# Graph convolution on one core: GpSimd's row gathers written out in one line, without index copies, with a wait ahead of every third quad instead of every second

## The chip, the cores and the metric

The kernel runs on one core of one Trainium2 chip. The metric is device time in microseconds; lower is better. Before the change the median of three runs is 4136.45 us (4135.78 to 4138.47).

## What is computed

A message-passing layer over a graph of N = 12,500 nodes and E = 400,000 edges, sorted by destination, then a residual and a layer norm. Float32 throughout. Per node there are 64 scalars and 32 vectors of three components (160 numbers). Cut to what matters:

```python
h_s = s @ lin1_ws * a * _inv(S_IN)                      # node table, 64 scalars
h_v = einsum('nci,cd->ndi', v, lin1_wv) * a * _inv(V_IN) # and 32 x 3 vectors
hid = silu(edge_scalars @ fc_w1 * _inv(R))
w1, w2, w3, w4, w5 = split(hid @ fc_w2 * _inv(FC_HID))   # per edge
es, ev = h_s[edge_src], h_v[edge_src]                    # the gather: 160 floats per edge
m = products of w1..w5, es, ev and the edge's 4 attributes
agg = segment_sum(m, edge_dst)
pre = node @ sc + agg @ lin2
out = layernorm(x + gated(pre))
```

## The kernel before

**Tiles, quads and rounds.** The edges are padded to 3128 tiles of 128. Four tiles (QT) are a quad; there are 782 quads. Eight quads (RING) are a round: 97 full rounds (ROUNDS) and a rest of six quads (REST). A first block (`setup_block`) builds the node table `h_table` in DRAM and loads the edge columns, `src_cols` (`m.src`, 128 x 3128 int32, the source node of each edge) among them. It is over at about 100 us. The second block (`edge_block`) does the rest; each engine runs its own written-out order, and semaphores tie them together. A value `misses` selects a general path (`Else`) that this input does not take.

**One quad in the main path.**
- GpSimd gathers the rows of `h_table` for its 512 edges: four indirect DMAs (line 645), each of 128 rows of 640 bytes, into one of eight slots of `rows` (slot q % 8). Each adds 16 to `rows_loaded[slot]`.
- TensorE makes the edge weights `psw` out of `hid` (line 960), every second quad also the hidden layer of two more quads (`psx`, line 950). ScalarE turns `psx` into `hid` (line 687).
- VectorE waits for `w_ready` and for `rows_loaded`, multiplies weights and rows into `prod` (lines 524, 534, 535), and makes `sel` and `shifts` (lines 812, 821).
- TensorE sums each tile over its edges with `sel` into `pst_e` (line 969, eight instructions a quad) and adds 1 to `tiles_summed`. ScalarE copies the sum out (line 702).
- TensorE combines quads by `shifts` into `psg` (lines 979, 981), ScalarE copies it (line 697), SyncE stores it to `agg_table` (line 558).
- Once a round, one block of 128 nodes is finished: it is turned, multiplied (line 1003), gated and normalised in between the quads.

TensorE's order inside a quad q is: weights of q + 1, hidden layer if q is even, a step of the node layer in some quads, `combine` of q - 2, then `sum_tiles` of q (`round_of`, `tensor`).

**GpSimd's order before** (`edge_block`, `gpsimd`). It works by pairs of quads, v = 0 to 3 in round I. The offsets of an indirect DMA are read from a column of 128 numbers. In the loop over rounds, a pair's eight columns are first copied from `m.src` into the small tile `idx` (`copy_indices`, line 635); the copy for the next pair is put in the middle of a pair, behind its fourth gather. Ahead of each pair, other than the first two, stands a wait for `tiles_summed` and one for the index copy (`idx_ready`), and a step of `order_seen`.

```python
if not early:
    pool.wait_ge(tiles_summed, I * RING + 2 * v - 2)
pool.wait_ge(idx_ready, RING // 2 * I + v + 1)
pool.sem_inc(order_seen, 1)
```

With q = I * RING + 2v the first of these waits lets quad q begin when quad q - 3 is summed. Round 0 is written out, rounds 1 to 96 are a loop (line 656 is its head), and the rest is written out again. There are 3128 gathers and 391 index copies.

SyncE's queue carries the stores of sums and the loads of node blocks, ScalarE's queue the loads of edge data (`es`, 256 KB every second quad; line 680) and, at the start, eight loads of the edges' attributes (`e_cols`, line 747) between the first and the second load of `es`.

Of the kernel before, what the change touches and what calls it, by code (L numbers as in the profile page):

```python
# [8 lines left out]
I32 = mybir.dt.int32  # L9
# [3 lines left out]
ds = bass.ds  # L13

P = 128
# [13 lines left out]
QT = 4  # L29
QUADS = TILES // QT  # L30
# [3 lines left out]
RING = 8  # L34
ROUNDS = QUADS // RING
REST = QUADS - ROUNDS * RING
QE = QT * P
CH = QE // 2
E4_ROUNDS = 12
E4_FIRST = E4_ROUNDS * RING * QT  # L40
E4_PIECES = 8
E4_PIECE = (TILES - E4_FIRST) // E4_PIECES
assert E4_FIRST + E4_PIECES * E4_PIECE == TILES and REST % 2 == 0

# [367 lines left out]
def edge_block(nc, io, m):  # L412

    with ExitStack() as ctx:
        def sb(name, shape, dt=F32):
            return ctx.enter_context(nc.sbuf_tensor(name, shape, dt))

        def sem(name):
            return ctx.enter_context(nc.semaphore(name))

        es = sb("es", [P, 2 * CH])
        hid = sb("hid", [P, 2 * CH])
        idx = sb("idx", [P, RING * QT], I32)
        rows = sb("rows", [P, RING * QT, F])
        prod = sb("prod", [P, 2, QT, PW])
        hot = sb("hot", [P, 2, 2 * QT, W8])
# [36 lines left out]
        hid_summed = sem("hid_summed")  # L463
        hid_ready = sem("hid_ready")
        w_ready = sem("w_ready")
        idx_ready = sem("idx_ready")
        order_seen = sem("order_seen")
        loads_seen = sem("loads_seen")
        rows_loaded = [sem(f"rows_loaded{u}") for u in range(RING)]
        hot_ready = sem("hot_ready")  # L470
# [2 lines left out]
        tiles_summed = sem("tiles_summed")  # L473
# [71 lines left out]
        def _(sp):  # L545
# [30 lines left out]
            def round_of(R, quads, first, loading, storing):  # L576
                for u in range(quads):
                    quad(R * RING + u, R * (RING // 2) + u // 2, u % 2, not first or u >= 2)
                    if loading and u == 0:
                        node_load(R - 2, P, main_bufs, 0, storing)  # L580
                    if storing and u == RING - 1:
                        node_store(R - 3, P)

            with sp.If(miss == 0):
# [3 lines left out]
                with sp.Fori(3, ROUNDS) as R:  # L588
                    round_of(R, RING, False, True, True)
                round_of(ROUNDS, REST, False, True, True)  # L590
                for b in range(2):
# [36 lines left out]
        @block.gpsimd  # L628
        def _(pool):
            miss = pool.value_load(m.misses[0:1, 0:1], min_val=0, max_val=CHECKS * P)  # L630

            def copy_indices(I, v):

                slots = slice(2 * QT * v, 2 * QT * v + 2 * QT)
                nc.gpsimd.tensor_copy(idx[:, slots], m.src[:, ds((I * RING + 2 * v) * QT, 2 * QT)]).then_inc(idx_ready, 1)  # L635

            def pair(I, v, following, early):

                if not early:
                    pool.wait_ge(tiles_summed, I * RING + 2 * v - 2)  # L640
                pool.wait_ge(idx_ready, RING // 2 * I + v + 1)
                pool.sem_inc(order_seen, 1)
                for j in range(2 * QT):
                    slot = 2 * QT * v + j
                    nc.gpsimd.indirect_dma_start(  # L645
                        out=rows[:, slot, :], out_offset=None, in_=m.h,
                        in_offset=bass.IndirectOffsetOnAxis(ap=idx[:, slot:slot + 1], axis=0)).then_inc(rows_loaded[slot // QT], 16)
                    if following and j == QT - 1:
                        last = v == RING // 2 - 1
                        copy_indices(I + 1 if last else I, 0 if last else v + 1)  # L650

            with pool.If(miss == 0):
                copy_indices(0, 0)
                for v in range(RING // 2):
                    pair(0, v, True, v < 2)
                with pool.Fori(1, ROUNDS) as I:  # L656
                    for v in range(RING // 2):
                        pair(I, v, True, False)
                for v in range(REST // 2):
                    pair(ROUNDS, v, v < REST // 2 - 1, False)  # L660
            with pool.Else():
                with pool.Fori(0, TILES) as t:
                    pool.wait_ge(g_idx, t + 1)
                    pool.sem_inc(g_seen, 1)
                    nc.gpsimd.indirect_dma_start(
                        out=rows[:, 0, :], out_offset=None, in_=m.h,
                        in_offset=bass.IndirectOffsetOnAxis(ap=idx[:, 0:1], axis=0)).then_inc(g_rows, 16)
                    pool.wait_ge(g_copy, t + 1)
                    pool.sem_inc(g_seen, 1)
                    nc.gpsimd.indirect_dma_start(  # L670
                        out=m.agg, out_offset=bass.IndirectOffsetOnAxis(ap=row[:, 0:1], axis=0),
                        in_=gsum[:], in_offset=None, compute_op=ALU.add).then_inc(g_added, 16)
# [3 lines left out]
        def _(act):  # L676
# [48 lines left out]
            def round_of(R, quads, first, turning, gating):  # L725
                rest = quads < RING
                for u in range(quads):
                    i, b = R * (RING // 2) + u // 2, u % 2
                    if b == 0 and not (rest and u == quads - 2):
                        activate(i + 1, True, not (rest and u == quads - 4))  # L730
                    if gating and u == 1:
                        node_gates(R - 3, P)
                    if turning and u == 5:
                        node_copy(R - 2, P)
                    if turning and u == 7:
                        node_copy_last(R - 2, P)
                    if u >= 2 or not first:
                        copy_out(R * RING + u - 2, i - 1, b, not first or u >= 4)
                    copy_tiles(R * RING + u, b, u % 4)
                    if gating and u == 6:  # L740
                        node_std(R - 3, P)

            with act.If(miss == 0):
# [8 lines left out]
                with act.Fori(3, ROUNDS) as R:  # L752
                    round_of(R, RING, False, True, True)
                round_of(ROUNDS, REST, False, True, True)
                for b in range(2):
# [36 lines left out]
        def _(dve):  # L792
# [62 lines left out]
            def node_normalise(k, width, stored):  # L855
                r = slice(0, width)
                dve.wait_ge(n_std, k + 1)
                if stored:
                    dve.wait_ge(n_out, 16 * k)
                dve.sem_inc(n_tick, 1)  # L860
                nc.vector.reciprocal(rstd[r, :], rstd[r, :]).then_inc(n_rstd, 1)
                dve.wait_ge(n_rstd, k + 1)
                nc.vector.tensor_scalar(yn[r, :], y[r, :], aggr[r, 0:1], rstd[r, :], ALU.subtract, ALU.mult).then_inc(n_norm, 1)
# [8 lines left out]
            def round_of(R, quads, first, finishing, stored):  # L872
                for u in range(quads):
                    products(R, u, first and u < 2, first and u < 4)
                    if finishing and u == 2:
                        node_residual(R - 3, P, xr, stored)
                    if finishing and u == 3:
                        node_stats(R - 3, P)
                    if finishing and u == 4:
                        node_moments(R - 3, P)  # L880
                    if finishing and u == 5:
                        node_variance(R - 3, P)
                    if finishing and u == 7:
                        node_normalise(R - 3, P, stored)

            with dve.If(miss == 0):
# [8 lines left out]
                with dve.Fori(E4_ROUNDS, ROUNDS) as I:  # L895
                    round_of(I, RING, False, True, True)
                round_of(ROUNDS, REST, False, True, True)
                node_normalise(ROUNDS - 3, P, True)
# [244 lines left out]
```

## Time and profile before

| | |
|---|---|
| median of 3 runs | 4136.45 us (4135.78 to 4138.47) |
| profiled execution, its own time | 4141.62 us |
| its span, first to last instruction of the program | 4139.7 us |
| TensorE matmul busy | 4024.8 us (97%) |
| TensorE weight load busy | 1723.0 us (42%) |
| VectorE busy | 2443.4 us (59%) |
| ScalarE busy | 2021.9 us (49%) |
| GpSimd busy | 3086.2 us (75%) |
| mean granted clock of TensorE | 0.995 of full speed |
| HBM traffic | 122 GB/s over the span |

Durations and times of the rows come from the one profiled execution; the runs give the time. Busy is the time in which an engine works on instructions, without register, branch and semaphore instructions and the issuing of DMAs. Matmuls are pipelined and their ends are modelled. Idle time before an instruction is put down to what ended it; "issue" is time in which the engine waited for nothing that the profile shows. PE is TensorE, PEld its weight loads, DVE VectorE, ACT ScalarE, POOL GpSimd, SP SyncE; a q behind a name is that engine's sequencer. L645 is line 645 of the kernel before.

### The profile page before, as it was taken

To read this page: it belongs to the slowest core of one execution; us is meant where nothing else is said; L and a number is where in the kernel's file an instruction comes from. 1 tells how busy PE (TensorE), PEld (TensorE's weight loads), DVE (VectorE), ACT (ScalarE), POOL (GpSimd) and SP (SyncE) were. 2 spreads that over 40 slices of the span, in tenths; PEclk is the share of its full clock that TensorE was granted. 3 is DMA by queue.
4 is the path that set the end of the run, shared out by engine and by line. 5 is a ranking of instruction groups with operands and counts; after the bars stand their busy time and mean duration, and the time that the engine had idled before them with its cause. 6 is when DMAs were issued, how large, how long until landed. Compare 5 with 4: busy or idle time off the path is not lost.

```text
span 4139.7 us, 73620 instructions
## 1 busy us (share of the span) xinstructions
PE 4024.8 (97%) x15455; PEld 1723.0 (42%) x15455; DVE 2443.4 (59%) x7618; ACT 2021.9 (49%) x5183; POOL 3086.2 (75%) x3530
## 2 busy tenths in 40 slices
PE   8899999999999999999999999999999999999997
PEld 6334444444444444444444444444444444444443
DVE  4556556665655655665565565566566556556564
ACT  3345454454545454545445454545454544545454
POOL 0777777777777777777777777777777777777774
PEclk9999999999999999999999999999999999999998
DMA  7544444444444444444444444444444444444443
GB/s 217 152 121 117 124 118 122 117 121 122 118 124 117 123 116 122 117 123 119 122 118 121 122 117 122 119 122 118 122 117 123 119 123 119 121 123 119 124 118 80
DMA packets 395130, 507.06 MB, mean 122 GB/s; under 512 B 71315, under 2 KB 277904, under 8 KB 394724
## 3 DMA queue, kind: packets, MB, share of 16 engines
q0 software_dynamic: 150144, 256.45, 26.3%
q1 hardware_dynamic: 172386, 133.82, 11.0%
q10 hardware_dynamic: 72578, 116.54, 9.2%
q8 instruction: 8, 0.13, 0.0%
q14 instruction: 14, 0.11, 0.0%
HBM read 426.47 MB, written 80.06 MB: 122 GB/s over the span
## 4 chain that ended last, share of the span: by engine, by line
POOL 56%; issue 27%; PE 9%; DMA 3%; DVE 1%; POOLq 1%; ACT 0%; ACTq 0%; DVEq 0%; SPq 0%
POOL rows L645 54%; PE psw L960 3%; DMA rows<-h_table,idx 2%; PE pst_e L969 2%; POOL idx L635 2%; PE psg L979 1%; PE psg L981 1%; PE psx L1003 1%; DVE prod L524 1%; PE psx L950 1%; DMA es<-in_esP 0%; DVE prod L534 0%; DVE prod L535 0%; POOLq L656 0%; PE psx L988 0%
## 5 line engine op out<-in xcount | busy, mean ns | idle before, releaser
L645 POOL DMA_INDIRECT rows<-h_table,idx x3128 | 2994.7, 957 | 905.2 <-issue 887.0
L524 DVE TENSOR_TENSOR prod<-psw,rows 128x384 f32<-128x384 f32 (+2 forms) x3128 | 1211.8, 449 | 1521.3 <-DMA rows<-h_table,idx 1459.0
L960 PE MATMUL psw<-fc,hid 128*128 128x480 f32 x3128 | 1470.0, 593 | 1.7 <-ACT hid L687 1.7
L697 ACT ACTIVATE aggsb<-psg 32x160 f32<-32x160 f32 x3128 | 922.1, 295 | 763.4 <-PE psg L981 735.8
L960 PEld LDWEIGHTS psw<-fc,hid 128*128 128x128 f32 x3128 | 530.6, 189 | 908.6 <-issue 904.1
L969 PE MATMUL pst_e<-prod,sel 128*32 128x448 f32 x6256 | 751.3, 552 | 68.2 <-DVE prod L535 66.4
L979 PE MATMUL psg<-tsum,shifts 128*128 128x448 f32 x1564 | 719.5, 542 | 1.4 <-ACT aggsb L697 1.4
L981 PE MATMUL psg<-tsum,shifts 128*128 128x448 f32 x1562 | 714.5, 539 | 0.0
L687 ACT ACTIVATE hid<-psx 128x512 f32<-128x512 f32 x391 | 233.5, 597 | 567.8 <-PE psx L950 564.8
L702 ACT ACTIVATE tsum<-pst_e 128x448 f32<-128x448 f32 x782 | 425.6, 544 | 53.9 <-PE pst_e L969 34.2
L981 PEld LDWEIGHTS psg<-tsum,shifts 128*128 128x128 f32 x1562 | 296.9, 190 | 290.6 <-issue 290.6
L950 PE MATMUL psx<-es,fc 128*128 128x512 f32 x782 | 401.4, 595 | 15.7 <-DMA es<-in_esP 15.7
L979 PEld LDWEIGHTS psg<-tsum,shifts 128*128 128x128 f32 x1564 | 275.0, 191 | 259.1 <-issue 239.1
L969 PEld LDWEIGHTS pst_e<-prod,sel 128*32 128x32 f32 x6256 | 123.1, 108 | 590.3 <-DVE prod L535 353.5
L821 DVE TENSOR_TENSOR shifts<-shift,tile_offset 128x256 f32<-128x256 f32 x782 | 326.5, 418 | 0.0
L534 DVE TENSOR_TENSOR prod<-psw,rows 128x256 f32<-128x256 f32 x782 | 321.7, 411 | 0.0
L535 DVE TENSOR_TENSOR prod<-psw,rows 128x256 f32<-128x256 f32 x782 | 321.4, 411 | 0.0
L812 DVE TENSOR_TENSOR sel<-hot,e_cols 128x128 f32<-128x128 f32 x782 | 225.8, 289 | 53.0
L950 PEld LDWEIGHTS psx<-es,fc 128*128 128x128 f32 x782 | 148.8, 191 | 181.9 <-issue 165.3
L687 ACT ACT_TABLE_LOAD x96 | 123.2, 1283 | 200.4 <-PE psx L950 191.2
L1003 PEld LDWEIGHTS psx<-w,turned 128*128 128x128 f32 (+1 forms) x980 | 166.7, 192 | 44.0 <-issue 40.4
L1003 PE MATMUL psx<-w,turned 128*128 128x192 f32 (+1 forms) x980 | 178.9, 330 | 2.2 <-ACT turned L711 2.2
(113 smaller groups left out, 1248.9 us busy)
## 6 DMA issues: line engine op xcount, KB each, us to landing
es<-in_esP ACTq DMA_DIRECT2D x391, 256.0 KB
agg_table<-aggsb SPq DMA_DIRECT2D x782, 80.0 KB
rows<-h_table,idx POOLq DMA_INDIRECT x3128
nag<-agg_table SPq DMA_DIRECT2D x96, 320.0 KB
out<-yn SPq DMA_DIRECT2D x97, 80.0 KB
h_table<-hrow ACTq DMA_DIRECT2D x24, 320.0 KB, 3.2
nxr<-in_x SPq DMA_DIRECT2D x96, 80.0 KB
xa<-in_xT SPq DMA_DIRECT2D x24, 256.0 KB, 2.6
```

The lines of the kernel that those rows point to most:

```text
L524: return nc.vector.tensor_tensor(out, w_part, ev, ALU.mult)
L645: nc.gpsimd.indirect_dma_start(out=rows[:, slot, :], out_offset=None, in_=m.h, in_offset=bass.IndirectOffsetOnAxis(ap=idx[:, slot:slot + 1 ...
L687: nc.scalar.activation(hid[:], psx[:], ACT.Silu, scale=HID ** -0.5).then_inc(hid_ready, 1)
L697: ins = nc.scalar.activation(aggsb[r, b, :], picked(psg[r, :], k), ACT.Copy)
L702: nc.scalar.activation(tsum[:, slot, :], pst[b][:, 0:PW], ACT.Copy).then_inc(tsum_copied, 1)
L821: nc.vector.tensor_tensor(shifts[:, u % 4, :, :, :].rearrange("p h k n -> p h (k n)"), m.shift[:].rearrange("p k n -> p (k n)").unsqueeze( ...
L950: nc.tensor.matmul(psx[:], m.fc1[:], es[:], start=True, stop=True).then_inc(hid_summed, 1)
L960: ins = nc.tensor.matmul(both[:, 0:256 + WN], hid[:, at:at + P], m.fc2[:], start=True, stop=True)
L969: ins = nc.tensor.matmul(pst[b][W * j:W * j + W, 0:PW], sel[:, b, j, :, :], prod[:, b, j, :], start=True, stop=True, tile_position=(0, W * j))
L979: ins = nc.tensor.matmul(psg[:, 0:PW], shifts[:, slot, 0, :, :], tsum[:, slot, :], start=True, stop=not before)
L981: ins = nc.tensor.matmul(psg[:, 0:PW], shifts[:, slot, 1, :, :], tsum[:, (slot + 3) % 4, :], start=False, stop=True)
L1003: ins = nc.tensor.matmul(out, left, right, start=(n == 0), stop=(n == len(steps) - 1), skip_group_check=True)
```

## The change

The index copies go. Each gather reads its offsets from the column of `m.src` itself. There is no loop and there are no pairs: all 782 quads are written out, 3128 gathers in one line. A wait for `tiles_summed` stands in front of the first gather of quads 3, 6, 9, ... 780 and asks for q - 2, so that quad q begins when quad q - 3 is summed, as before; between two such waits stand twelve gathers where eight stood. `idx` shrinks to one column, which only the general path uses; the semaphores `idx_ready` and `order_seen` go. Other engines, their orders and their waits stay.

```diff
+GROUP = 3
...
-        idx = sb("idx", [P, RING * QT], I32)
+        idx = sb("idx", [P, 1], I32)
...
-        idx_ready = sem("idx_ready")
-        order_seen = sem("order_seen")
...
-            def copy_indices(I, v):
-
-                slots = slice(2 * QT * v, 2 * QT * v + 2 * QT)
-                nc.gpsimd.tensor_copy(idx[:, slots], m.src[:, ds((I * RING + 2 * v) * QT, 2 * QT)]).then_inc(idx_ready, 1)
-
-            def pair(I, v, following, early):
-
-                if not early:
-                    pool.wait_ge(tiles_summed, I * RING + 2 * v - 2)
-                pool.wait_ge(idx_ready, RING // 2 * I + v + 1)
-                pool.sem_inc(order_seen, 1)
-                for j in range(2 * QT):
-                    slot = 2 * QT * v + j
-                    nc.gpsimd.indirect_dma_start(
-                        out=rows[:, slot, :], out_offset=None, in_=m.h,
-                        in_offset=bass.IndirectOffsetOnAxis(ap=idx[:, slot:slot + 1], axis=0)).then_inc(rows_loaded[slot // QT], 16)
-                    if following and j == QT - 1:
-                        last = v == RING // 2 - 1
-                        copy_indices(I + 1 if last else I, 0 if last else v + 1)
+            def gather(q, j, summed):
+
+                u = q % RING
+                if summed:
+                    pool.wait_ge(tiles_summed, summed)
+                t = q * QT + j
+                nc.gpsimd.indirect_dma_start(
+                    out=rows[:, u * QT + j, :], out_offset=None, in_=m.h,
+                    in_offset=bass.IndirectOffsetOnAxis(ap=m.src[:, t:t + 1], axis=0)).then_inc(rows_loaded[u], 16)
 
             with pool.If(miss == 0):
-                copy_indices(0, 0)
-                for v in range(RING // 2):
-                    pair(0, v, True, v < 2)
-                with pool.Fori(1, ROUNDS) as I:
-                    for v in range(RING // 2):
-                        pair(I, v, True, False)
-                for v in range(REST // 2):
-                    pair(ROUNDS, v, v < REST // 2 - 1, False)
+                for q in range(QUADS):
+                    for j in range(QT):
+                        gather(q, j, max(0, q - 2) if j == 0 and q % GROUP == 0 and q >= GROUP else 0)
```

## Rows read from the trace of the kernel before

**Rows 1.** The page, busy time of each engine with its share of the span.

```profile
PE 4024.8 (97%) x15455; PEld 1723.0 (42%) x15455; DVE 2443.4 (59%) x7618; ACT 2021.9 (49%) x5183; POOL 3086.2 (75%) x3530
```

**Rows 2.** The page, the chain that ended last, shares by engine and line.

```profile
POOL rows L645 54%; PE psw L960 3%; DMA rows<-h_table,idx 2%; PE pst_e L969 2%; POOL idx L635 2%; PE psg L979 1%; PE psg L981 1%; PE psx L1003 1%; DVE prod L524 1%; PE psx L950 1%; DMA es<-in_esP 0%; DVE prod L534 0%; DVE prod L535 0%; POOLq L656 0%; PE psx L988 0%
```

**Rows 3.** Who waited for whom: us in total, times, longest in us.

```profile
DVE prod L524 <- DMA rows<-h_table,idx: 1459.0, 756, 9.7
...
POOL rows L645 <- issue: 887.0, 3085, 0.3
...
PE pst_e L969 <- DVE prod L535: 66.4, 128, 3.3
...
POOL rows L645 <- PE pst_e L969: 15.6, 32, 6.7
```

**Rows 4.** Timeline of TensorE: start in us, duration in us, what, instructions merged.

```profile
2035.40 1.88 PE L960 MATMUL psw<-fc,hid 128*128 128x480 f32 x4
...
2042.04 1.88 PE L960 MATMUL psw<-fc,hid 128*128 128x480 f32 x4
...
2047.10 1.88 PE L960 MATMUL psw<-fc,hid 128*128 128x480 f32 x4
2048.81 0.91 PE L979 MATMUL psg<-tsum,shifts 128*128 128x448 f32 x2
...
2051.30 1.88 PE L960 MATMUL psw<-fc,hid 128*128 128x480 f32 x4
```

**Rows 5.** Timeline of GpSimd, mid-kernel; in brackets the idle time before.

```profile
2243.89 0.94 POOL L645 DMA_INDIRECT rows<-h_table,idx  x1 [0.30 <-issue]
2244.83 0.20 POOL L635 COPY idx<-src_cols 128x8 int32 x1
2245.20 0.97 POOL L645 DMA_INDIRECT rows<-h_table,idx  x1 [0.16 <-issue]
2246.47 0.94 POOL L645 DMA_INDIRECT rows<-h_table,idx  x1 [0.30 <-issue]
```

**Rows 6.** Groups of GpSimd: busy us, mean ns of one, idle before.

```profile
L645 POOL DMA_INDIRECT rows<-h_table,idx x3128 | 2994.7, 957 | 905.2 <-issue 887.0 <-PE pst_e L969 15.6 <-POOL idx L635 2.6
L635 POOL COPY idx<-src_cols 128x8 int32 (+1 forms) x391 | 90.3, 231 | 100.6 <-issue 99.3
```

**Rows 7.** Line 645: duration in ns min/median/max, first and last start.

```profile
L645 POOL DMA_INDIRECT rows<-h_table,idx x3128: 941/947/1193, 102.5 to 4091.7; - x196
```

**Rows 8.** Timeline of GpSimd at the start of the edge block.

```profile
101.40 0.19 POOL L635 COPY idx<-src_cols 128x8 int32<-128x8 int32 x1 [99.27 <-issue]
...
121.67 0.94 POOL L645 DMA_INDIRECT rows<-h_table,idx  x1 [0.30 <-issue]
129.31 0.94 POOL L645 DMA_INDIRECT rows<-h_table,idx  x1 [6.70 <-PE pst_e L969]
```

**Rows 9.** Timeline of TensorE at the start of the edge block.

```profile
122.23 2.08 PE L950 MATMUL psx<-es,fc 128*128 128x512 f32 x2 [8.93 <-DMA es<-in_esP]
124.23 1.51 PE L969 MATMUL pst_e<-prod,sel 128*32 128x448 f32 x8
...
127.48 0.96 PE L969 MATMUL pst_e<-prod,sel 128*32 128x448 f32 x8
```

**Rows 10.** Timeline of GpSimd, its last gather.

```profile
4091.73 0.95 POOL L645 DMA_INDIRECT rows<-h_table,idx  x1 [0.30 <-issue]
```

**Rows 11.** Timeline of GpSimd, the first gather of quad 204.

```profile
1148.51 0.95 POOL L645 DMA_INDIRECT rows<-h_table,idx  x1 [0.30 <-issue]
```

**Rows 12.** Timeline of TensorE, the sum of quad 201.

```profile
1144.47 0.96 PE L969 MATMUL pst_e<-prod,sel 128*32 128x448 f32 x8
```

**Rows 13.** The page, DMA queues that fetch instructions: packets, MB, share.

```profile
q8 instruction: 8, 0.13, 0.0%
q14 instruction: 14, 0.11, 0.0%
```

**Rows 14.** DMA issues by line: KB each, median us from issue to landing.

```profile
xz<-in_xzT SPq DMA_DIRECT2D x25, 64.0 KB, 2.5
```

## The prediction

> **What bounds the kernel now.** I read the busy shares first. TensorE's matmuls are busy for 97% of the span, GpSimd for 75% [rows 1], so TensorE looks like the bound. The chain of work that ended last says otherwise: 54% of it is GpSimd's gathers, and no TensorE line holds more than 3% [rows 2]. The waits decide between the two. VectorE idles 1459.0 us, 756 times, for rows to land, nearly once for each of the 782 quads; TensorE idles 66.4 us for VectorE's products; GpSimd waited for TensorE's tile sums for 15.6 us, of which one wait took 6.7 us [rows 3]. So rows are late, the products are late behind them, and TensorE has a little room. That it looks full comes from how the trace models matmuls: four psw matmuls last 1.88 us, but the next one starts 1.71 us after them, and a quad with nothing extra takes 2051.30 - 2047.10 = 4.20 us from start to start, one with the hidden layer 5.06 us, one with the node layer 6.64 us [rows 4]. The Trainium skill (Trainium Kernel Development and Optimization, Performance Expectations) says that matmul busy time is a bad metric for how close a kernel is to its limit, because matmuls are pipelined; the trace agrees by the 0.17 us between 1.88 and 1.71.
>
> GpSimd has no room at all. A gather is 0.95 us busy, then 0.30 us pass before the next: 1.25 us, wait or no wait in front [rows 5]. From the first gather behind the wait at 129.31 us to the last one at 4091.73 us [rows 8, 10] there are 3112 gathers, so 3111 steps of 3962.4 / 3111 = 1.2737 us. Nothing is in it that another engine holds up: the longest idle of GpSimd put down to "issue" is 0.3 us [rows 3]. The kernel is GpSimd's issue rate, plus a start and a tail.
>
> **The change, part by part.**
>
> Index copies. 391 copies of 231 ns mean go [rows 6]. They do not bring their whole length. A copy starts at the instant at which the gather before it ends, and the gather behind it starts 0.16 us after the copy, where without a copy 0.30 us would pass [rows 5]. So the step with a copy is 0.231 + 0.16 - 0.30 = 0.091 us longer than a plain one. The gather right behind a copy takes 0.97 us [rows 5], against a median of 0.947 us [rows 7]: another 0.023 us. Together 0.114 us a copy. Three of the 391 lie ahead of 129.31 us, where GpSimd waits for TensorE anyway, and bring nothing. 388 x 0.114 = 44.2 us, all on the path. Low end: the typical copy is 0.20 us [rows 5], so 0.06 us each and 23 us. High end: the gathers' mean is 957 ns over a median of 947 ns [rows 6, 7]; if that excess were all the copies' doing, 3128 x 0.010 = 31 us would go too, less the 9 us that I have counted. I take 44.
>
> Registers, branches and the semaphore step on order_seen. They run on GpSimd's queue while the gather before them still works: a pair's first gather has the same 0.30 us in front as its neighbours. Cover: the 0.95 us of the gather. I take 0; in the code without a loop nothing of them is left to be uncovered.
>
> Index operand. The address comes from a column of src_cols instead of a column of idx, one element of four bytes in each partition either way. No row shows the other one; the nearest is the plain gather, at 0.947 us. I take 0, and a few ns either way are in the range.
>
> Waits, steady part. Before, 389 pairs wait for sum q - 3 ahead of quad q; after, 260 groups do, for the same sum. In none of the steady part does GpSimd wait now. The tightest place I found outside the start: quad 204 starts at 1148.51 us, the sum of quad 201 ended at 1144.47 + 0.96 = 1145.43 us [rows 11, 12], 3.08 us earlier. A released wait needs 129.31 - (127.48 + 0.96) = 0.87 us to let a gather go [rows 8, 9], so 2.2 us of slack are left at the worst. The change makes quads come 0.06 us sooner each (5.04 instead of 5.09 us), and TensorE follows: it idles 66.4 us for products now and can give 42 of them. Its bunching inside a round (6.64 us in one quad, 4.20 in others, mean about 5.0) is made up within that round, so the slack does not run down over rounds. I take 0. Queued behind a waiting gather are only more gathers; VectorE waits for them.
>
> Waits, start. This part costs. Before, quads 0 to 3 go without a wait, and quad 4 waits for the second sum: GpSimd is idle from 122.6 to 129.31 us [rows 8]. After, quads 0 to 2 go, and quad 3 waits for the first sum. TensorE is held there by the load of es, which lands at 122.23 us; the first sum ends at 124.23 + 1.51 = 125.74 us [rows 9]. Quad 3 then starts at 125.74 + 0.87 = 126.6 us, quad 4 four steps of 1.259 us later, at 131.65 us instead of 129.31: +2.3 us. The next group wait, quad 6 at 141.7 us for the sum of quad 3, is met: that quad's rows are issued by 131.6 us. Four fewer gathers compete with es, so es may land up to 1 us earlier: +1 to +2.5 us, I take 2.3. That the first gather no longer waits for the first copy brings nothing, as it runs up against the same wait.
>
> Code. 3128 gathers stand one behind the other, where a loop body was run 96 times. That code has to be fetched. The program of before, some two to three thousand instructions over all engines by its listing, came in 22 instruction packets of 0.24 MB with a share of 0.0% [rows 13]. GpSimd's new listing is about as long again, so some 22 packets more (estimate). Fetched ahead, they cost nothing; fetched on demand, each would stall GpSimd for about a small load, 2.5 us in the nearest row [rows 14]. Bounds 0 and 55 us. I take 0, since every block of this code lasts over 100 us, long against 2.5 us, and rounds 0 of every engine are straight code of that kind already: GpSimd's steps there are 1.25 us as later. The Trainium skill (Runtime: NRT & Kernel Launch, Instruction fetch mechanics) has the sequencer fetch 16 KiB blocks of 256 instructions while the current one runs, at a cost that is mostly hidden; by it there would be some 13 blocks. No run shows yet whether this holds at this length.
>
> Tail. The last rows, the last sums, the stores and the last two node blocks follow the last gather unchanged: 4139.7 - 4091.7 = 48 us.
>
> **Sum.** -44.2 + 2.3 = -42 us on a span of 4139.7 us: 4097.7 us. The profiled execution's own time is 4141.62 us, 1.9 us over its span and 5.2 us over the median of 4136.45 us. Against the median: 4094 us.
>
> **Rivals.**
>
> 1. Fetching the straight code stalls GpSimd (this is the one on the other side). Place: each new block of its code. 22 x 2.5 = 55 us against 42 gained: 4149 us. It makes the kernel slower by over 0.2% (8.3 us, about what a measurement of this kernel can tell from no change) if a block costs over 2.3 us. Against it: length of a block and the fetches so far, that stall nothing. 0.05 for that, and 0.06 for a smaller stall or another that leaves it within 0.2%.
>
> 2. TensorE is the bound, as its 97% say. Then nothing changes, 4136 us; what speaks against it is the 1459 us of VectorE. I put it into the same 0.06. In its weaker form it is only the floor: all idle time of TensorE for products is 66.4 us, so no speed of GpSimd brings more than that, about 4070 us. It is reached if the gathers' excess goes with the copies: 0.06.
>
> 3. The group waits bite. If TensorE's unevenness uses up the 2.2 us of slack once a round, GpSimd loses a few tenths each time; 0.3 us x 97 rounds = 29 us, 4123 us. Near it lies the low price of the copies: 4094 + 21 = 4115 us. Together 0.15.
>
> My forecast, a gain of 32 to 60 us, has 0.68.
>
> **Numbers.** The likeliest case gives 4094 us. The range reaches down to 4074 us and up to 4124 us, to take in the low price of the copies and rival 3; outside are rival 1, no change, and the floor. Faster 0.88 (0.68 + 0.15, and the 0.06 of the floor, less a little for rival 3 going further), same 0.07, slower 0.05.
>
> **What would show it.** Copies gone; step from gather to gather 1.259 us mean, 0.30 us in front of every gather, at group heads too; one wait near 7 to 10 us ending near 126.6 us, and none over 0.5 us later; last gather at about 4049 us; TensorE's idle time for products down to some 25 us; the instruction packets about doubled. The forecast is wrong if gaps of 1 us or more stand in GpSimd's row every hundred gathers or so (rival 1), if gathers at q = 3, 6, 9, ... wait for pst_e (rival 3), or if plain gathers take another time than 0.947 us.

## The result and the profile after

| | before | after |
|---|---|---|
| median | 4136.49 us (6 runs, 4135.78 to 4138.47) | 4096.98 us (6 runs, 4093.79 to 4099.06) |
| ratio | | 0.9903, 95% interval 0.989 to 0.9916 |
| profiled execution: its time, its span | 4141.62 us, 4139.7 us | 4100.85 us, 4098.9 us |

The change makes the kernel 39.5 us faster; 42 us were forecast. The page after, its busy times; they answer to [rows 1]:

```profile
PE 4022.3 (98%) x15455; PEld 1723.7 (42%) x15455; DVE 2435.7 (59%) x7618; ACT 2021.6 (49%) x5183; POOL 2988.7 (73%) x3139
```

GpSimd is 98 us less busy, yet the span is only 41 us shorter: between a copy and the gather behind it GpSimd paused for 0.16 us, and between the same two gathers, now without the copy, it pauses for 0.30 us: 391 x 0.14 = 55 us of the 98 come back as idle time. The page's chain, its groups of lines 637 (the gather, 645 before) and 953 (the tile sum, 969 before), and its instruction queues:

```profile
POOL 72%; issue 23%; DMA 1%; PE 1%; DVE 0%; ACT 0%; ACTq 0%; POOLq 0%; SPq 0%; DVEq 0%
...
L637 POOL DMA_INDIRECT rows<-h_table,src_cols x3128 | 2987.1, 955 | 1061.7 <-issue 1052.2
...
L953 PE MATMUL pst_e<-prod,sel 128*32 128x448 f32 x6256 | 751.2, 552 | 29.5 <-DVE prod L534 26.9
```

```profile
q14 instruction: 38, 0.31, 0.0%
q8 instruction: 8, 0.13, 0.0%
```

The chain lies on GpSimd even more than before: its gathers and the issue gaps between them are 95% of it. TensorE idles 26.9 us for products where it idled 66.4 us [rows 3]. The program's code came in 46 packets instead of 22 [rows 13]. Who waited for whom, after:

```profile
DVE prod L523 <- DMA rows<-h_table,src_cols: 1436.5, 764, 3.9
POOL rows L637 <- issue: 1052.2, 3125, 100.2
...
PE pst_e L953 <- DVE prod L534: 26.9, 63, 3.1
...
POOL rows L637 <- PE pst_e L953: 9.5, 3, 8.9
```

The one idle of 100.2 us is the time ahead of the first gather. Three idle times of GpSimd, 9.5 us, are put down to tile sums. Of these 8.9 us are one wait; the other two are as short as the 0.3 us in front of any gather. The wait is in the timeline of GpSimd at the start, with the last gather behind it:

```profile
102.36 1.11 POOL L637 DMA_INDIRECT rows<-h_table,src_cols  x1 [100.21 <-issue]
...
116.27 0.95 POOL L637 DMA_INDIRECT rows<-h_table,src_cols  x1 [0.30 <-issue]
126.14 0.94 POOL L637 DMA_INDIRECT rows<-h_table,src_cols  x1 [8.92 <-PE pst_e L953]
...
4050.09 0.95 POOL L637 DMA_INDIRECT rows<-h_table,src_cols  x1 [0.30 <-issue]
```

and TensorE's timeline at the same place, which answers to [rows 9]:

```profile
122.11 2.08 PE L934 MATMUL psx<-es,fc 128*128 128x512 f32 x2 [8.29 <-DMA es<-in_esP]
124.12 1.71 PE L953 MATMUL pst_e<-prod,sel 128*32 128x448 f32 x8
```

From 126.14 us to 4050.09 us there are 3115 steps of 3923.95 / 3115 = 1.2597 us, against 1.2737 us before.

### The profile page after: what moved, and what is told of

The parts are those of the page before. It is cut to its first block, busy times and chain, and to the rows that moved or that the text cites. A ratio compares the mean times of both kernels' runs of the same rounds, so it can differ in the third digit from the quotient of the medians.

```text
span 4098.9 us, 71781 instructions
## 1 busy us (share of the span) xinstructions
PE 4022.3 (98%) x15455; PEld 1723.7 (42%) x15455; DVE 2435.7 (59%) x7618; ACT 2021.6 (49%) x5183; POOL 2988.7 (73%) x3139
## 4 chain that ended last, share of the span: by engine, by line
POOL 72%; issue 23%; DMA 1%; PE 1%; DVE 0%; ACT 0%; ACTq 0%; POOLq 0%; SPq 0%; DVEq 0%
POOL rows L637 72%; DMA es<-in_esP 0%; DMA rows<-h_table,src_cols 0%; PE psx L987 0%; PE pst_e L953 0%; ACTq L731 0%; DVE prod L523 0%; PE psg L963 0%; DMA rows<-in_xT 0%; PE psx L934 0%; DMA agg_table<-aggsb 0%; ACT L701 0%; PE psg L965 0%; ACT aggsb L681 0%; POOLq L415 0%
## 5 line engine op out<-in xcount | busy, mean ns | idle before, releaser
L637 POOL DMA_INDIRECT rows<-h_table,src_cols x3128 | 2987.1, 955 | 1061.7 <-issue 1052.2
L953 PE MATMUL pst_e<-prod,sel 128*32 128x448 f32 x6256 | 751.2, 552 | 29.5 <-DVE prod L534 26.9
```

The source lines that it names most:

```text
L637: nc.gpsimd.indirect_dma_start(out=rows[:, u * QT + j, :], out_offset=None, in_=m.h, in_offset=bass.IndirectOffsetOnAxis(ap=m.src[:, t:t + ...
L953: ins = nc.tensor.matmul(pst[b][W * j:W * j + W, 0:PW], sel[:, b, j, :, :], prod[:, b, j, :], start=True, stop=True, tile_position=(0, W * j))
```

## The experiments

Each run is compared with the kernel before on its own chip; the before column is that comparison's.

| run | median us | before us | ratio | 95% interval |
|---|---|---|---|---|
| e1_pairs | 4098.13 | 4138.49 | 0.99 | 0.9885 to 0.9915 |
| e2_copies_back | 4138.2 | 4138.49 | 0.9998 | 0.9989 to 1.0007 |
| e3_copy_per_quad | 4159.13 | 4138.49 | 1.005 | 1.0036 to 1.0064 |
| e4_loose | 4092.13 | 4138.49 | 0.9889 | 0.9874 to 0.9904 |
| e5_copy_moved | 4136.53 | 4137.51 | 0.9996 | 0.9987 to 1.0005 |
| e6_tight | 4239.28 | 4137.51 | 1.0247 | 1.0231 to 1.0263 |
| e7_three_of_four | 4061.42 | 4137.51 | 0.9816 | 0.9803 to 0.983 |
| e8_loose_es_early | 4086.29 | 4137.51 | 0.9878 | 0.9863 to 0.9893 |
| e9_small_sel_shifts | 4063.95 | 4139.99 | 0.9816 | 0.9803 to 0.9829 |
| e10_es_early | 4092.22 | 4139.99 | 0.9882 | 0.9867 to 0.9897 |
| e11_changed_again | 4091.05 | 4138.63 | 0.9882 | 0.9866 to 0.9899 |
| e12_best_again | 4083.43 | 4138.63 | 0.9866 | 0.985 to 0.9883 |

### The parts of the change one by one: e1, e2

```diff
-GROUP = 3
+GROUP = 2
...
-gather(q, j, max(0, q - 2) if j == 0 and q % GROUP == 0 and q >= GROUP else 0)
+gather(q, j, max(0, q - 2) if j == 0 and q % GROUP == 0 and q >= 2 * GROUP else 0)
```

> The changed kernel with a wait ahead of every second quad again (quads 4, 6, 8, ... ask for sum q - 3, quads 0 to 3 go free as before the change); no copies, no loop. Theory: the grouping matters at the start alone. Quad 4 begins at about 129.0 us instead of 131.3 us, every later gather is 2.3 us earlier, the step between gathers stays at 1.26 us: 4094.7 us, 2.3 us under the changed kernel. Rival (three quads between waits is worth something in the steady part): over 4100 us, with waits for tile sums in GpSimd's row after 140 us.

A ratio of 0.99, with an interval that holds the changed kernel's 0.9903. The median is 4098.1 us, not the 4094.7 us expected, but the times cannot tell 2.3 us; the timeline can, and has the shift in place (GpSimd, then TensorE):

```profile
121.57 0.95 POOL L637 DMA_INDIRECT rows<-h_table,src_cols  x1 [0.30 <-issue]
128.98 0.94 POOL L637 DMA_INDIRECT rows<-h_table,src_cols  x1 [6.46 <-PE pst_e L953]
```

```profile
127.72 0.96 PE L953 MATMUL pst_e<-prod,sel 128*32 128x448 f32 x8
```

Quad 4 starts at 128.98 us and the last gather at 4048.2 us, 1.9 us ahead of the changed kernel. The step is (4048.2 - 129.0) / 3111 = 1.2598 us, as in the changed kernel. Grouping by three is worth nothing in the steady part and costs these 2 us at the start. In the span they are lost to a tail of 50.9 us (4099.0 - 4048.2) where the changed kernel had 48.8 us; the tail differs by as much between two executions of the changed kernel (50.7 us in e11).

e2 puts the copies back, and keeps the straight code:

```diff
+            def copy_indices(q):
+                slots = slice(q % RING * QT, q % RING * QT + 2 * QT)
+                nc.gpsimd.tensor_copy(idx[:, slots], m.src[:, q * QT:(q + 2) * QT]).then_inc(idx_ready, 1)
...
+                if j == 0 and q % 2 == 0:
+                    pool.wait_ge(idx_ready, q // 2 + 1)
-                    in_offset=bass.IndirectOffsetOnAxis(ap=m.src[:, t:t + 1], axis=0)).then_inc(rows_loaded[u], 16)
+                    in_offset=bass.IndirectOffsetOnAxis(ap=idx[:, t:t + 1], axis=0)).then_inc(rows_loaded[u], 16)
...
+                        if j == QT - 1 and q % 2 == 0 and q + 2 < QUADS:
+                            copy_indices(q + 2)
```

> As e1_pairs, and the 391 index copies are back at their old places, with their waits; still no loop, no register work and no step of order_seen. It differs from the kernel before only in being written out. Theory: the copies are the whole gain (0.114 us each, 44 us on top of e1_pairs), the loop cost nothing: 4136 to 4139 us, the time of before. Rival (loop, registers, branches or order_seen cost part of it): under 4130 us. Rival (fetching the straight code costs something that the gain hid): over 4142 us.

4138.2 us, 0.9998 of before, interval 0.9989 to 1.0007. So the loop, its registers and branches, and the step of order_seen had cost nothing that a time shows, and neither does the straight code. That the one gain did not hide the other's cost is seen in the idle time ahead of the gathers, 905.2 us with the loop [rows 6] and 905.1 us without. The copies are the gain: 4138.2 - 4098.1 = 40.1 us, 0.103 us a copy. Both rivals fall.

### What a copy costs: e3, e5

e3 makes 782 copies of four columns, each behind the second gather of a quad:

```diff
-                        if j == QT - 1 and q % 2 == 0 and q + 2 < QUADS:
-                            copy_indices(q + 2)
+                        if j == 1 and q + 1 < QUADS:
+                            copy_indices(q + 1)
```

> As e2_copies_back, with a copy of four columns for every quad (782 copies, placed behind the second gather of the quad before) instead of a copy of eight columns for every pair. Theory: a copy costs GpSimd 0.09 us in its own step and 0.02 us in the next gather, whatever its width: 782 x 0.114 = 89 us on top of e1_pairs, 4182 to 4184 us. Rival (the cost goes by the columns copied): as e2_copies_back, 4137 us. Rival (a copy costs its whole 0.23 us): 4270 us.

4159.1 us: 61 us over e1, 0.078 us a copy. None of the three expectations met it. The groups of GpSimd, first of e2, then of e3:

```profile
L645 POOL DMA_INDIRECT rows<-h_table,idx x3128 | 3000.4, 959 | 905.1 <-issue 823.0 <-POOL idx L635 63.9 <-PE pst_e L964 18.2
L635 POOL COPY idx<-src_cols 128x8 int32<-128x8 int32 x391 | 90.2, 231 | 100.8 <-issue 99.5
```

```profile
L645 POOL DMA_INDIRECT rows<-h_table,idx x3128 | 3003.8, 960 | 848.6 <-issue 767.8 <-POOL idx L635 64.1 <-PE pst_e L964 16.7
L635 POOL COPY idx<-src_cols 128x4 int32<-128x4 int32 x782 | 151.6, 194 | 103.5 <-issue 99.3
```

The gathers' totals of this pair are not compared: the median gather is 949 ns in e2 and 946 ns in e3, and the changed kernel itself has 947 ns in one execution and 949 ns in another (e11). The copy itself was 194 ns in e3, not 231, so I took the place for the dear part, and e5 moved e2's 391 copies to behind the second gather:

```diff
-                        if j == QT - 1 and q % 2 == 0 and q + 2 < QUADS:
+                        if j == 1 and q % 2 == 0 and q + 2 < QUADS:
```

> As e2_copies_back, with each of the 391 copies behind the second gather of its even quad instead of behind the fourth. Theory (drawn from e3_copy_per_quad, where a copy cost 0.078 us and took 194 ns, not 231): the dear part of a copy's price is its place. At a quad's end it meets VectorE's sel and shifts, which read two operands from SBUF; away from them it costs 0.19 + 0.16 - 0.30 us and 0.02 us in the next gather, 391 x 0.078 = 30 us on top of e1_pairs: 4128 us, mean copy 0.195 us, steps of 1.2695 us. Rival (the number of copies or their width sets the price): 4138 us as e2_copies_back.

4136.5 us, 0.9996 of before: the rival's time. The copies became shorter, as the theory had it, but the kernel did not. Its groups show how:

```profile
L645 POOL DMA_INDIRECT rows<-h_table,idx x3128 | 3013.1, 963 | 904.9 <-issue 823.8 <-POOL idx L635 63.7 <-PE pst_e L964 17.4
L635 POOL COPY idx<-src_cols 128x8 int32<-128x8 int32 x391 | 78.8, 202 | 100.4 <-issue 99.2
```

The copies took 90.2 - 78.8 = 11.4 us less, and the gathers 3013.1 - 3000.4 = 12.7 us more; the median gather is 949 ns in both. (One profiled execution of each.) That the long copies were collisions is seen in where they stood: in e2 the 74 copies that began while VectorE made `shifts` took 296 ns in the mean, in e5 the 326 that began during its products took 201 ns. The added time of the gathers stands at the ends of quads, but not only where the copy had stood. The last gather of a pair's first quad went from 967 to 979 ns in the mean, and that of its second quad, behind which neither run has a copy, from 975 to 996 ns. So the time won on the copies came back in the gathers; how the shifted copies bring that about was not followed.

A copy's own part is 0.20 + 0.16 - 0.30 = 0.06 us in its step (0.05 us for e3's four columns, 0.19 us) and 0.02 us in the next gather. In e3 that is the whole price, 0.078 us. In e5, at the same distance from a quad's end, it was 0.10 us: 0.01 us of the difference is the wider copy, and no run says why e5's gathers were hit more and e3's were not.

### What the collisions are: e9

The timeline of the changed kernel, VectorE and GpSimd together, shows one:

```profile
2003.35 0.95 POOL L637 DMA_INDIRECT rows<-h_table,src_cols  x1 [0.30 <-issue]
2003.80 0.41 DVE L533 TENSOR_TENSOR prod<-psw,rows 128x256 f32<-128x256 f32 x1
2004.13 0.41 DVE L534 TENSOR_TENSOR prod<-psw,rows 128x256 f32<-128x256 f32 x1
2004.46 0.41 DVE L805 TENSOR_TENSOR shifts<-shift,tile_offset 128x256 f32<-128x256 f32 x1
2004.60 1.09 POOL L637 DMA_INDIRECT rows<-h_table,src_cols  x1 [0.30 <-issue]
```

The gather at 2004.60 us begins while VectorE makes shifts, and takes 1.09 us; the gather before it takes 0.95 us. The products beside that one read `psw`, which lies in PSUM, and `rows`; shifts and sel (lines 805, 796) read two tiles in SBUF. Counted over the whole trace of the changed kernel, behind quad 2: 332 gathers begin while shifts runs and take 1014 ns in the mean, 129 begin during sel and take 977 ns, 43 begin during `hot` (line 782, two inputs in SBUF as well) and take 960 ns. The 1209 that begin during the products take 946 ns, as do those that begin with VectorE idle. It is the start that counts: 29 gathers that began up to 0.15 us ahead of a sel took 946 ns as well.

e9 cuts shifts and sel to a few elements (`full` holds in round 0 alone). It builds on e8, the changed kernel without its wait at the start (below; 4086.3 us):

```diff
+                nt = QT if full else 1
+                nw = W8 if full else 1
...
-                    sel[:, b, :, :, :], hot[:, u // 2 % 2, QT * b:QT * b + QT, :].unsqueeze(2).to_broadcast([P, QT, K4, W8]),
+                    sel[:, b, 0:nt, :, 0:nw], hot[:, u // 2 % 2, QT * b:QT * b + nt, 0:nw].unsqueeze(2).to_broadcast([P, nt, K4, nw]),
...
+                ns = P if full else 2
...
-                    shifts[:, u % 4, :, :, :].rearrange("p h k n -> p h (k n)"),
+                    shifts[:, u % 4, :, :, :].rearrange("p h k n -> p h (k n)")[:, :, 0:ns],
```

> As e8_loose_es_early, with VectorE's sel and shifts cut to a few elements each from quad 8 on (what they held from the first quads is used again, so the sums go to wrong places and with wrong weights). Theory: gathers longer than 0.947 us are those whose first 0.2 us fall on one of these two instructions, which read two operands from SBUF. Then the mean gather falls from 953 ns to 947 ns, the step from 1.258 to 1.251 us, the last gather starts near 4015 us, and the time is 4064 us, or a few us above where TensorE's floor (4061 us with TensorE starting 10 us later) holds it. Rival (the long gathers come from something else, as DMA traffic or ScalarE): mean gather at 953 ns and 4086 us.

4063.95 us. Line 637 of e9, and below it of the changed kernel (count, min/median/max in ns), and e9's group:

```profile
L637 POOL DMA_INDIRECT rows<-h_table,src_cols x3128: 942/946/1134, 102.1 to 4013.9; - x196
```

```profile
L637 POOL DMA_INDIRECT rows<-h_table,src_cols x3128: 941/947/1196, 102.4 to 4050.1; - x196
```

```profile
L637 POOL DMA_INDIRECT rows<-h_table,src_cols x3128 | 2960.2, 946 | 1052.5 <-issue 1052.2 <-PE pst_e L956 0.3
```

The mean gather is now its median, 946 ns, and the time is 22.3 us under e8. So the gathers' excess, 2987.1 - 2960.2 = 26.9 us in the changed kernel, is these two instructions of VectorE; the count above gives the same, 332 x 0.068 + 129 x 0.031 = 26.6 us. The Trainium skill (SBUF — State Buffer, Who interferes with whom) says that a VectorE instruction with two SBUF inputs contends with a GpSimd instruction that reads SBUF, as its second input comes through an interface that the two share. The trace agrees in which instructions collide; the delay in the row above is 0.14 us, less than the 0.27 us that shifts still had to run.

### The waits: e4, e6, e8, e10

e4 asks for what the eight slots need, and no more:

```diff
-gather(q, j, max(0, q - 2) if j == 0 and q % GROUP == 0 and q >= GROUP else 0)
+gather(q, j, max(0, q - 5) if j == 0 and q % GROUP == 0 and q >= GROUP else 0)
```

> The changed kernel with the wait of each third quad loosened to what the eight slots of rows need: quad q asks for sum q - 6 instead of q - 3. Theory: the one wait at the start (8.9 us ahead of quad 3) goes, GpSimd runs from 102.4 us without a stop, nothing else changes: last gather near 4041 us, 4088 us in all, and TensorE's idle time for products falls from 27 to about 18 us. Rival (TensorE, held at the start by the load of es until 122 us, is now the bound): 4095 to 4097 us, with VectorE no longer waiting for rows.

4092.1 us, ratio 0.9889. The wait is gone and the last gather starts at 4041.6 us, as the theory had it; the time is 4 us over its 4088 us, and TensorE idles 22.1 us for products, not 18. Line 637 of e4:

```profile
L637 POOL DMA_INDIRECT rows<-h_table,src_cols x3128: 942/946/1198, 102.3 to 4041.6; - x196
```

e6 tightens the wait of the changed kernel by one quad instead (it asks for `q - 1`):

> The changed kernel with each third quad's wait one quad tighter: quad q asks for sum q - 2 instead of q - 3. Theory: the slack of 1.4 us or more that the waits had is less than the 5.04 us that this takes away, so GpSimd waits at nearly all 260 group heads. From a head: 8 gathers 9.8 us, 4 us from the last gather's end to the sum's start, 0.96 us sum, 0.87 us release are 15.6 us a group at the least instead of 15.1: +0.5 to +1.7 us a group, 4220 to 4540 us. Rival (waits are not near deciding): 4097 us.

```profile
POOL rows L637 <- issue: 1008.4, 2980, 100.1
...
POOL rows L637 <- PE pst_e L953: 167.5, 148, 12.1
```

4239.3 us. GpSimd's idle time for tile sums is 167.5 us, 148 times; the time is at the low end of what was expected and the waits are fewer. I read it so that once GpSimd is late TensorE catches up and the next heads pass; that was not tried. TensorE in turn idles 153.2 us for products, where it idled 26.9 us. The step from one quad of room to the next is worth 142 us: waits that cost nothing at q - 3 cost 3.5% at q - 2.

e10 and e8 send the second load of `es` ahead of the eight loads of `e_cols`, e10 with the changed kernel's waits and e8 with e4's:

```diff
                 load(0)
+                activate(0, False, True)
                 for q in range(E4_PIECES):
                     tiles = slice(E4_FIRST + q * E4_PIECE, E4_FIRST + (q + 1) * E4_PIECE)
                     act.dma_start(m.e4[:, tiles, :], io["e4T"][:, tiles, :]).then_inc(e4_loaded, 16)
-                activate(0, False, True)
```

> The changed kernel with its own waits, and only ScalarE's order at the start changed: the eight loads of e_cols go out behind the second load of es. Theory: the first tile sum ends near 115.5 us instead of 125.8 us, before GpSimd has issued its first twelve gathers (117.2 us), so the wait at quad 3 costs nothing: last gather near 4036 us and 4086 us, as e8_loose_es_early. Rival (the looser waits are needed for it): 4090 us or more, with waits for tile sums in GpSimd's row.

> As e4_loose, and ScalarE issues its eight loads of e_cols behind the second load of es instead of ahead of it, so that TensorE is not held by es until 122 us. Theory: GpSimd is the bound from its first gather in both, so the gathers end when they did: 4091 to 4093 us as e4_loose; TensorE has 10 us more to give, all of which turn into idle time for products. Rival (TensorE's late start still costs in e4_loose): 4084 to 4088 us.

e10: 4092.2 us, the rival's time, though its interval reaches down to the theory's. The wait did not go, it moved to quad 6:

```profile
136.58 0.94 POOL L637 DMA_INDIRECT rows<-h_table,src_cols  x1 [3.54 <-PE pst_e L953]
```

e8: 4086.3 us. I had expected the time of e4, with TensorE idling more; TensorE idles 20.9 us for products (22.1 us in e4), and the mean gather is 953 ns (955 ns in e4; e10 has 953 ns too). Whether the gathers really collide less after an early start is not shown: the same kernel has 952 ns in e12. The intervals of e4, e8 and e10 overlap, so their order is not shown. Two more runs put e8 beside the changed kernel on one chip:

> The changed kernel itself, on one chip with e12, so that the two can be compared without a chip between them: 4097 us, 0.990 of before.

> The kernel of e8_loose_es_early, beside the changed kernel on one chip. Theory: without the wait at the start (8.9 us) it is 9 to 11 us under e11_changed_again, 4086 to 4088 us. Rival (4086 us in e8 was that chip's): within 3 us of e11_changed_again.

4083.4 us (4080.07 to 4086.62) against 4091.1 us (4088.16 to 4102.26): every run of the one is under every run of the other, by 7.6 us in the medians. That is between what the theory (9 to 11 us) and the rival (3 us) had expected, and near the 8.5 us that the wait at the start took in e11. So the wait at the start can be had back, and e8's kernel is faster than the changed one. The changed kernel's own ratio came out at 0.9882 here and at 0.9903 above, with intervals that overlap; its gain is known to some 5 us, no closer.

### TensorE's floor: e7

```diff
-                    for j in range(QT):
+                    for j in range(QT if q < RING else QT - 1):
...
-                dve.wait_ge(rows_loaded[u], 16 * QT * (I + 1))
+                dve.wait_ge(rows_loaded[u], 16 * (QT - 1) * I + 16 * QT)
```

> The changed kernel without the fourth gather of each quad from quad 8 on (774 of 3128 gathers left out, the old rows in the slot are used again). Theory: GpSimd stops being the bound and TensorE's floor shows. The changed kernel's idle time of TensorE for products is 27 us: 4068 to 4074 us, VectorE's idle time for rows near zero and GpSimd waiting at group heads. Rival (TensorE, 98% busy, is already the bound): 4090 to 4097 us. Rival (the gathers load TensorE or VectorE through memory too): under 4055 us.

4061.4 us, with the waits turned round:

```profile
POOL rows L637 <- PE pst_e L953: 983.4, 258, 8.3
POOL rows L637 <- issue: 738.9, 2096, 100.3
...
DVE prod L523 <- DMA rows<-h_table,src_cols: 91.5, 41, 9.7
```

A quarter of the gathers less brings 36 us, and now GpSimd waits 983 us at nearly all group heads, and VectorE hardly waits for rows. TensorE idles 1.6 us for products. Neither rival met the time. TensorE is the next bound, 36 us below the changed kernel, 7 us lower than expected.

## The prediction against the runs

- **What bounds the kernel.** Right. With less on GpSimd the time falls, and TensorE's 97% were no bound; TensorE gave 66.4 - 26.9 = 39.5 us of its idle time. At 4061 us it is the bound (e7).
- **Copies.** 44.2 us were forecast; the step fell by 0.0140 us, 3115 x 0.0140 = 43.6 us in the profile, and e2 against e1 gives 40.1 us. The sum was right. What it was made of was incomplete: I took the mean copy of 231 ns as the copy's own. By e2 and e5 it is 0.20 us, and the rest are collisions with VectorE's sel and shifts. The low end, 23 us at 0.06 us a copy, would have come if the gathers had taken over these collisions when the copies went. They did not: their total fell from 2994.7 to 2987.1 us, by nearly the 9 us of the slower gathers behind copies. Moving the copies did hand collisions on (e5), taking them out did not.
- **The gathers' excess.** I held the range open for the case that it would go with the copies. The mean only went from 957 to 955 ns; the excess is VectorE's (e9).
- **Registers, branches, order_seen, operand.** Taken as 0; e2 bears it out in the time for all but the operand, as it reads idx again. For that the median gather does, 947 ns before and after. That a wait in front changes nothing is shown by [rows 11], a pair's first gather with 0.30 us in front; [rows 5], which the prediction names for it, has no such gather.
- **Waits, steady part.** Taken as 0, right (e1 against the change). The tightest group head, quad 36, started at 293.78 us, 1.85 us after the sum of quad 33 ended at 290.97 + 0.96 us, closer than the 3.08 us that I had used. e6 shows how near the edge was.
- **Waits, start.** +2.3 us forecast, 131.34 - 129.31 = +2.0 us measured. Place and sign were right. The step that missed is the release, 0.87 us in the sum and 126.14 - (124.12 + 1.71) = 0.31 us in the run. In the kernel before, a wait for the copy and the step of order_seen stood behind the released wait; in e1, without either, the release takes 128.98 - (127.72 + 0.96) = 0.30 us, and in e2, which keeps the wait for the copy, 129.52 - (128.25 + 0.96) = 0.31 us. So it was the step of order_seen, as far as the one wait in each run can tell. A first sum that ended 0.09 us later than forecast and one long gather in quad 3 (its four steps took 5.20 us, not 5.04) took back 0.25 us of the 0.56 us. es did not land earlier for want of four gathers (122.11 against 122.23 us).
- **Code.** 22 further packets estimated, 24 came, and the gaps between gathers are (1052.2 - 100.2) / 3124 = 0.305 us in the mean, with none above 0.32 us but the wait at the start. The rival that put the stall there is out. The Trainium skill (Runtime: NRT & Kernel Launch, Instruction fetch mechanics) has this fetch mostly hidden; here no gap shows it. By the Trainium skill's blocks of 16 KiB the prediction counted some 13; the 24 packets that came are of 8 KB (38 packets, 0.31 MB in the rows above), as many bytes as 12 such blocks.
- **Tail and sum.** Last gather at 4050.1 us (4049 forecast), tail 48.8 us (48). Span 4098.9 us against 4097.7 us, median 4097.0 us against 4094 us.
- **The floor.** "About 4070 us" was 9 us too high: idle time in front of the tile sums is not all the room that TensorE has.

## What to carry to other kernels

Price an instruction on the bounding engine by the change in start-to-start steps around it, not by its duration: of a copy's 0.23 us, 0.14 us were hidden in a gap that came back when it went. When an instruction is slow because of a neighbour on another engine, moving it can hand the collision on to the instruction that takes its place in time (e5); less of the colliding kind is what brought time (e9). And count the waits of a start-up by which event they ask for: grouping more between waits was free here in the steady part, and at the start it can ask for work sooner than it did.

## What the runs showed of the hardware

- Three thousand gathers in a straight line run as fast as in a loop: a median of 947 ns and 0.30 us in front, before and after.
- An indirect gather's time on GpSimd depends on what VectorE is doing as it begins: 946 ns with VectorE idle or reading one of its two inputs from PSUM, 1014 ns in the mean while shifts, with both inputs in SBUF, runs, 1196 ns at the longest.
- A gather behind a wait starts 0.30 us after the instruction that releases it, the gap it has without a wait; with a semaphore step between them it was 0.87 us in the one wait that shows it [rows 8, 9].
